# Scatters of the third batch's rows held to two per step of the fourth batch's attention

### Which function is being tuned?

```python
x = x + attention(ctx, layernorm(x), mask)      # (4, 1024, 256), 4 heads of 64
h = layernorm(x).reshape(4096, 256)
scores = sigmoid(h @ gate_w.T)                  # (4096, 64)
topk_idx = top_8(mask_groups(scores + bias))    # the best 4 of 8 groups only
topk_w = 2.5 * scores[topk_idx] / sum
pos = running count of e's tokens;  valid = pos < 256
buf[e, pos] = h[token]                          # 64 experts x 256 slots
y = silu(buf @ w_gate) * (buf @ w_up) @ w_down
out[token] += y[e, pos] * topk_w * valid
return x + out
```

### What does the change do?

Batches 0 and 1 keep their pace. The 32 scatters of half (2,0) now wait for the steps 108 to 123 (counted from 0), two to a step, and the 32 of half (2,1) for the steps 124 to 139. Steps 108 to 143 are those of batch 3. `paced` is used by the planner, so that the orders that it makes for the engines can change with it, and by POOL's program for the wait. Batch 3's own scatters stay without a pace, but behind these on POOL.

```diff
+PACED = {(B - 2, 0): 2, (B - 2, 1): 2}
+SECOND_PACED = 16
...
     def paced(self, b, x, q, k):
-        if (b, x) < (B - 2, 0):
-            return NKT * PR * (2 * b + x + 2) + (TOPK * q + k) // 2
+        first = NKT * PR * (2 * b + x + 2) if (b, x) < (B - 1, 0) else None
+        if (b, x) == (B - 2, 1):
+            first = NKT * PR * 2 * (B - 1) + SECOND_PACED
+        return None if first is None else first + (TOPK * q + k) // PACED.get((b, x), 2)
...
-                if plan.paced(b, x, q, k) and k % 2 == 0:
+                if plan.paced(b, x, q, k) and (TOPK * q + k) % PACED.get((b, x), 2) == 0:
                     pool.wait_ge(s["values_done"], plan.paced(b, x, q, k) + 1)
```

### What does the profiler show before the change?

The page is one execution under the profiler, slowest core; times in us unless marked ns, Lnnn a source line. Parts: engine busy times, 40 slices in busy tenths (PEclk is TensorE's granted clock), DMA queues, the critical chain, the costliest instruction groups (busy, mean ns, idle before and its releaser), DMA issues.

```text
span 1084.7 us, 13234 instructions
## 1 busy us (share of the span) xinstructions
PE 892.0 (82%) x3848; PEld 620.6 (57%) x3848; DVE 654.9 (60%) x1956; ACT 462.3 (43%) x930; POOL 581.8 (54%) x522
## 2 busy tenths in 40 slices
PE   3869999999999999999999998986069999889200
PEld 1546566655655665665665655875058887767100
DVE  4485537886588977669868686766514443333106
ACT  3743676734666464575553443343023332222000
POOL 3540042302574663485556757377738888888840
PEclk9888999999999999999999998988579999999655
DMA  7729901102212142211032803011659999998689
GB/s 253 281 61 381 349 1 42 40 21 61 98 61 78 62 138 76 101 59 37 30 98 58 312 26 110 29 30 38 244 161 309 305 265 155 168 157 133 71 268 392
DMA packets 85334, 150.77 MB, mean 139 GB/s; under 512 B 14089, under 2 KB 53049, under 8 KB 83215
## 3 DMA queue, kind: packets, MB, share of 16 engines
q1 hardware_dynamic: 54543, 112.32, 30.0%
q0 software_dynamic: 30720, 37.61, 17.6%
HBM read 69.19 MB, written 97.45 MB: 154 GB/s over the span
## 4 chain that ended last, share of the span: by engine, by line
PE 58%; DVE 12%; issue 9%; POOL 8%; DMA 7%; ACT 5%; POOLq 0%; SPq 0%; ACTq 0%; DVEq 0%
PE ps_o L1257 18%; PE ps_u L1154 6%; PE ps_s L1233 5%; PE ps_s L1235 5%; PE ps_u L1177 4%; PE ps_u L1321 4%; POOL sum L1111 3%; PE ps_o L1252 3%; PE ps_u L1269 3%; POOL out_rows L1111 3%; DMA out_rows<-again,row_ids 3%; PE ps_u L1165 2%; PE ps_o L1330 2%; DMA again<-out_rows 2%; DMA sum<-again,row_ids 1%
## 5 line engine op out<-in xcount | busy, mean ns | idle before, releaser
L1044 POOL DMA_INDIRECT slot_rows<-rows,slot_idx x256 | 251.5, 982 | 247.0 <-PE ps_o L1257 133.4
L1580 DVE TENSOR_REDUCE mp<-ps_u 128x1 f32<-128x512 f32 x256 | 164.5, 685 | 57.8 <-PE ps_u L1177 55.7
L1450 ACT ACTIVATE probs<-ps_s 128x512 f32<-128x512 f32 x256 | 139.4, 596 | 140.0 <-PE ps_s L1235 116.7
L1111 POOL DMA_INDIRECT sum<-again,row_ids x84 | 130.1, 1548 | 26.1 <-issue 21.0
L1257 PE MATMUL ps_o<-probs,pool 128*128 128x512 f32 (+1 forms) x288 | 137.9, 601 | 2.5 <-ACT den L1471 2.5
L1321 PE MATMUL ps_u<-again 128*128 128x256 f32 x512 | 122.7, 383 | 0.0
L1257 PE MATMUL ps_o<-probs,V 128*128 128x512 f32 (+1 forms) x216 | 102.5, 596 | 4.5 <-ACT den L1471 4.5
L1059 POOL TENSOR_TENSOR pool<-pool,rs_y 128x1024 f32<-128x1024 f32 (+1 forms) x20 | 33.0, 1650 | 131.6 <-DVEq L1575 130.5
L1752 DVE TENSOR_SCALAR again<-ps_o,again 128x256 f32<-128x256 f32 x128 | 56.1, 480 | 76.0 <-DMA sum<-again,row_ids 53.7
L1235 PE MATMUL ps_s<-qbT,Kb 65*128 65x512 f32 (+1 forms) x252 | 101.9, 404 | 0.0
L1154 PE MATMUL ps_u<-wqkv_s,lnT 128*128 128x512 f32 (+1 forms) x256 | 97.2, 514 | 4.2 <-ACT lnT L1373 3.2
(11 more groups left out here) (190 smaller groups left out, 1580.5 us busy)
## 6 DMA issues: line engine op xcount, KB each, us to landing
again<-in_wexp SPq DMA_DIRECT2D x64, 384.0 KB, 7.5
slot_rows<-rows SPq DMA_DIRECT2D x2, 10272.0 KB, 34.7
again<-slot_rows SPq DMA_DIRECT2D x64, 321.0 KB, 4.9
sum<-rows SPq DMA_DIRECT2D x2, 4352.0 KB, 27.6
again<-sum SPq DMA_DIRECT2D x8, 1024.0 KB, 11.2
Kb<-K SPq DMA_DIRECT2D x16, 275.5 KB, 4.0
pool<-in_x SPq DMA_DIRECT2D x4, 1024.0 KB, 5.4
xres<-in_x SPq DMA_DIRECT2D x8, 512.0 KB
```

What stands on the lines that cost most here:

```text
L1044: pool.indirect_dma_start(out=slot_rows, out_offset=bass.IndirectOffsetOnAxis(ap=slot_idx[x][:, q, k:k + 1], axis=0), in_=rows[x][:, q, :] ...
L1111: pool.indirect_dma_start(out=(out, *sums)[e % PLANES], out_offset=bass.IndirectOffsetOnAxis(ap=row_ids[:, e % RING, t:t + 1], axis=0), in ...
L1450: act.activation(probs[:, n % NPR, hh, :], ps_s[:, u % NSC, :], ACT.Exp).then_inc(s["probs_made"], 1)
L1580: v.tensor_reduce(mp[:, i, tile, half:half + 1], bank((*t, i))[:, :], AX.X, ALU.max).then_inc(s["emptied_vec"], 1)
```

### What were the times without the change?

| | |
|---|---|
| median of 3 runs | 1086.14 us |
| profiled execution, its own time | 1086.43 us |
| span of its trace | 1084.7 us |
| PE busy | 892.0 us (82%) |
| POOL busy | 581.8 us (54%) |
| DVE busy | 654.9 us (60%) |
| ACT busy | 462.3 us (43%) |
| granted TensorE clock, mean of the span | 0.92 |

### What was expected?

PE was taken to bound the attention and POOL what follows. From 1086.1 us, 30.6 us for the later last scatter less 1 us regained in the attention gave 1116 us, range 1106 to 1125.

### Did it help?

The kernel now needs 2.9% more time.

| | before | after |
|---|---|---|
| median | 1086.99 us (1081.51 to 1093.77, 10 runs) | 1119.19 us (1114.16 to 1121.80, 10 runs) |
| ratio | | 1.0292, 95% interval 1.0265 to 1.0320 |
| profiled execution, its own time | 1086.43 us | 1116.41 us |
| span of its trace | 1084.7 us | 1114.6 us |

The account below looks back on a forecast made before the run.

Parts of the forecast that it names:

- The waits set the start of the backlog: POOL before batch 3's scatters: step 139 ends near 734.9 us, plus 2.6 us for the last pair, free near 737.5 us.
- The length of the backlog: Batch 3's 64 scatters on POOL: 82 us at 1.28 us each plus some 3 us of pauses, ending near 822.6 us.
- A later last scatter moves the end by as much: POOL after the scatters: little idle time while adding expert results, so the scatters' 30.6 us delay moves the end equally.
- Nothing to win in the attention: Attention: fewer scatters beside it or another planner order give back 1 us, with several us either way left in the range.
- The way to a faster kernel that it named: Late batches 2 and 3: attention loses stalls, ends some 20 us sooner, experts lose less to colliding transfers; about 1080 us.
- The later routing of batch 3 stays hidden: Routing of (3,0) waits until about step 123, that of (3,1) for step 139; both stay hidden behind POOL's queue.

### Why was the prediction right?

**The main cause.** POOL takes its work in order, and the 64 scatters of batch 3 stand behind those of batch 2. The change makes the last pair of batch 2 wait for step 139 of the attention, which ends at 731.1 us; before, batch 2 had been scattered by 686.7 us. So the backlog of batch 3 starts at 735.08 us instead of 699.98, its last scatter at 821.99 instead of 791.01, and the experts, which wait for it, run unchanged behind it. (The start moves by 35 us and the last scatter by 31, mainly as POOL's 2.78 us of residual work and waits for data lay inside the backlog before and lie ahead of it now.) The kernel takes 1119.19 us instead of 1086.99. With the last pair put at step 131 it took 1089.81 us, at step 135 1107.61 us, and with the waits alone, every engine's order as before, 1118.82 us: the waits suffice for the whole loss, and its size follows the time at which the last scatter of batch 2 is out.

**The waits set the start of the backlog: right, its time 2.4 us too late.** The prediction said that POOL is free for batch 3 near 737.5 us, by 734.9 us for the end of step 139 and 2.6 us for the last pair. It was 735.1 us. Step 139 ends at 731.1 us after the change and at 732.2 us before it: the step that the prediction took for 139 was step 140. These are the lines of step 139 and step 141 in the chain of waits of the kernel before:

```profile
730.49 1.73 PE ps_o L1252 x8
...
737.79 1.73 PE ps_o L1252 x8
```

The prediction left room for two steps between the one at 733.18 us and the last two at 740.48 us; the chain has only one there, the second of these lines. On the other side, the last pair did not start at the end of step 139 but at 732.53 us, 1.4 us later, behind the pair before it, which a pause of 2.08 us had held up. The two slips, 3.8 us too late and 1.4 us too early, partly cancel.

**The length of the backlog: right in kind, and 3 us short.** Expected were 82 us of scatters and 3 us of pauses, 85 us; from the first start to the last end it was 87.9 us (821.99 + 0.97 - 735.08). The scatters were as expected at 1.28 us each. One of the two pauses took 5.14 us instead of 1.9. It fell into the load of the experts' weights, the other one outside. Both slips, 2.4 us too late at the start and 3 us too short behind it, nearly cancel. So it is luck that the end of the last scatter (822.6 us expected, 822.96 measured) fits better than its parts.

**A later last scatter moves the end by as much: right.** In the eight traces of this study the last scatter starts between 791.0 and 822.0 us, and the rest of the span is between 292.6 and 294.3 us in each of them.

**Nothing to win in the attention: right.** The prediction gave it 1 us. Between 720 and 740 us PE is busy 19.72 us before and 19.84 us after; step 139 ends 1.1 us sooner. The way to a faster kernel that it named, an attention that loses its stalls and ends 20 us sooner, did not come about: the stop between steps 134 and 135 is still there.

**The later routing of batch 3 stays hidden: right.** The slot numbers of the first half of (3,0) were there at 696.66 us (697.52 before), far ahead of 735 us. Those of (3,1) came at 750.7, 768.1 and 780.6 us, a few us later than before, and POOL needed none of them yet. The prediction had feared more for (3,0) than there was: its wait on the scatters of (2,0) was over before it mattered.

**What the prediction did not see.** The new plan holds a second obstacle that would do most of the harm alone. The planner, which reckons with the waits, puts the residual of half (3,1) on POOL ahead of all of batch 3's scatters. With that plan and the waits taken out the kernel still took 1109.86 us (1086.22 before), as POOL stood idle 29.44 us for the load of that residual; with the residual put back behind 16 scatters of (3,0) it took 1090.73 us. In the change itself this costs nothing to be seen, as the residual (at 710.17 us) lies within the paced stretch. The two causes do not add: 24 us and 32 us alone, 32 us together.

### What carries over to other kernels?

Before a queue's work is spread over a later stretch, look at what stands behind it in the same queue: here it cost 3.6 us when the last paced scatter was out a few us after the next half's data was ready, and nearly every us by which it was later than that was paid. Idle time of an engine ahead of such a backlog is not to be given away for a smoother load. And where a plan made in advance reckons with a wait, the wait cannot be taken out alone: the order made for it stays, and cost 24 us here.

### What did the runs show of the hardware?

GpSimd makes a pause at every 32nd of the 256 scatters. In the kernel before, the last four of them took 1.93 to 2.02 us, the earlier four 2.38 to 3.44 us, with what wait for data or a step lies in them; the 128 indirect DMAs that add the expert results have no such pause. In four of the eight traces one pause fell into the load of the experts' weights, when the 16 DMA engines were full, and it became 5.14 us (after the change), 5.63 us (only the second half of batch 2 paced), 6.00 us (the new orders without the waits) and 6.26 us (the last pair at step 135). In the other four the same pause came outside that load and took 1.96 to 2.13 us. These are the DMA view of after from 766 to 776 us (busy tenths in 40 slices, then the issues with the median time to landing) and POOL's and DVE's timelines there:

```profile
DMA  9999999999999999999999999999999999999999
...
slot_rows<-rows,slot_idx POOLq DMA_INDIRECT x5, 5.3
```

```profile
769.60 0.97 POOL L1051 DMA_INDIRECT slot_rows<-rows,slot_idx  x1 [0.30 <-issue]
775.71 0.97 POOL L1051 DMA_INDIRECT slot_rows<-rows,slot_idx  x1 [5.14 <-issue]
```

```profile
774.06 0.19 DVE L1657 TENSOR_SCALAR sc<-th 128x64 f32<-128x64 f32 x1 [3.38 <-ACT th L1502]
```

A scatter took 5.3 us to land there, and 2.5 us as the median of 740 to 830 us. That GpSimd waits in the pause for older scatters to drain is an inference from these numbers; no run varied it alone. The Trainium skill says in "DMA: Bandwidth & Descriptors", section "Queues, rings and completion order", that a DMA engine takes turns between its queue rows, a packet at a time; the slower landing beside the weight loads agrees. In "SBUF — State Buffer", section "SBUF: two separate sides", the Trainium skill names another reason for which GpSimd can be late with descriptors, a VectorE operation in a two-port mode. That is not what made this pause long: for 3.38 us of its 5.14 us VectorE was idle, and the 1.76 us that remain are less than the 3.2 us by which it was longer than usual.
